# Four expert layers: tokens moving past stationary first weights, instead of weights moving past stationary tokens

**Trace summary.** How to read it: one execution, slowest core, us unless ns; L and a number is a source line. 1 busy time by engine, 2 the same in 40 slices (tenths; PEclk the granted TensorE clock), 3 DMA queues, 4 the chain that set the end, 5 groups by cost and what they waited for, 6 DMA issues and landing times.

```text
span 2095.3 us, 21760 instructions
## 1 busy us (share of the span) xinstructions
PE 1584.9 (76%) x6178; PEld 1052.4 (50%) x6179; DVE 1007.1 (48%) x1867; ACT 698.8 (33%) x1220; POOL 328.0 (16%) x384
## 2 busy tenths in 40 slices
PE   5877549999995788766677664896489964776894
PEld 2554445767673545433334224464457742365782
DVE  3233352222224546439999995444533343255552
ACT  2233322333333464243433412232223323112442
POOL 0000002222211000000000000463044400004660
PEclk9877559999997799877878876898589977867997
DMA  8000051110102000123333325124411120111223
GB/s 287 1 0 0 9 192 36 33 35 31 35 20 88 0 0 1 78 94 101 102 118 94 111 70 201 63 86 128 161 58 63 61 95 27 28 40 59 89 82 128
DMA packets 91429, 152.07 MB, mean 73 GB/s; under 512 B 22701, under 2 KB 70510, under 8 KB 90222
## 3 DMA queue, kind: packets, MB, share of 16 engines
q1 hardware_dynamic: 74062, 107.66, 15.5%
q0 software_dynamic: 15744, 43.01, 6.3%
q10 hardware_dynamic: 1568, 0.71, 0.1%
HBM read 116.45 MB, written 34.90 MB: 72 GB/s over the span
## 4 chain that ended last, share of the span: by engine, by line
PE 59%; DVE 19%; DVEq 7%; ACT 6%; DMA 3%; issue 3%; SPq 1%; ACTq 1%; POOL 0%; POOLq 0%
PE PS L843 13%; PE PS L864 11%; DVE W L2137 7%; DVEq L2135 4%; PE PS L852 4%; PE PS L464 3%; PE PS L203 3%; PE PS L839 3%; PE PS L1302 2%; PE PS L793 2%; PE PS L862 2%; PE PS L825 2%; PE PS L505 2%; DMA W<-rows_y 2%; DVE W L2131 1%
## 5 line engine op out<-in xcount | busy, mean ns | idle before, releaser
L756 POOL DMA_INDIRECT S<-rows_x,SOURCE x164 | 158.9, 969 | 1268.4 <-DVE SOURCE L1029 1198.4
L843 PE MATMUL PS<-W,S 128*128 x624 | 295.9, 608 | 6.4 <-DVE S L1034 3.6
L864 PE MATMUL PS<-W,S 128*128 x1092 | 254.9, 380 | 0.4 <-DVE S L1059 0.4
L2028 PE MATMUL PS<-W,WS 128*128 128x512 f32 x256 | 163.6, 798 | 94.0 <-DVE W L2140 94.0
L1034 DVE COPY S<-PS 128x256 f32<-128x256 f32 x164 | 69.6, 424 | 318.0 <-PE PS L825 318.0
L760 POOL DMA_INDIRECT rows_y<-S,TARGET x164 | 161.2, 983 | 379.5 <-DVE S L1057 226.8
L864 PEld LDWEIGHTS PS<-W,S 128*128 128x128 f32 x1092 | 198.8, 191 | 23.0 <-issue 1.0
L843 PEld LDWEIGHTS PS<-W,S 128*128 128x128 f32 x624 | 120.6, 195 | 111.3 <-issue 105.8
L1137 ACT ACTIVATE S<-PS 128x512 f32<-128x512 f32 (+1 forms) x125 | 66.3, 530 | 282.6 <-PE PS L843 199.4
L2028 PEld LDWEIGHTS PS<-W,WS 128*128 128x128 f32 x256 | 62.9, 258 | 186.7 <-DVE W L2140 111.1
L2137 DVE TENSOR_TENSOR_SCAN W<-W 128x2048 f32<-128x2048 f32 x32 | 141.6, 4424 | 2.4
(11 more groups left out here) (411 smaller groups left out, 2382.4 us busy)
## 6 DMA issues: line engine op xcount, KB each, us to landing
W<-in_w SPq DMA_DIRECT2D x2, 8192.0 KB, 25.1
W<-rows_y SPq DMA_DIRECT2D x32, 512.0 KB, 7.4
W<-in_w SPq DMA_DIRECT2D x4, 4096.0 KB, 13.0
W<-rows_bc SPq DMA_DIRECT2D x32, 512.0 KB, 5.0
WS<-rows_bc SPq DMA_DIRECT2D x32, 512.0 KB, 4.1
rows_x<-S SPq DMA_DIRECT2D x16, 512.0 KB, 5.8
W<-in_w SPq DMA_DIRECT2D x2, 2048.0 KB, 18.6
S<-rows_x,SOURCE POOLq DMA_INDIRECT x164, 2.8
```

Of the source, the lines that this page charges most:

```text
L756: pool.indirect_dma_start(xc[j % DEPTH], None, k.dram["rows_x"], bass.IndirectOffsetOnAxis(k.SOURCE[:, j:j + 1], 0)).then_inc(xc_loaded[j ...
L843: mm = nc.tensor.matmul(up_bank(s)[:, b * 512:(b + 1) * 512], xct[:, ct, :], w1[:, ct, bass.ds(e, 1), b * 512:(b + 1) * 512], start=ct == ...
L864: mm = nc.tensor.matmul(out[:, 0:CH], ht[s][:, f, :], w2[:, bass.ds(e, 1), f, :], start=f == 0, stop=f == inner - 1)
L2028: mm = nc.tensor.matmul(bank(ct), ident, h_all[g % 2][:, ct, n % group, :], start=False, stop=n == states - 1)
```

**Timings so far.**

| what | value |
|---|---|
| median of 3 runs | 2097.25 us (2097.19 to 2098.65) |
| the profiled execution | 2097.15 us |
| its span | 2095.3 us |
| PE (TensorE) busy | 1584.9 us (76%), 6178 records |
| PEld (weight load, overlaps PE) busy | 1052.4 us (50%) |
| DVE (VectorE) busy | 1007.1 us (48%) |
| ACT (ScalarE) busy | 698.8 us (33%) |
| POOL (GpSimd) busy | 328.0 us (16%) |
| L852, the transposes of hidden values | 734 records, 107.8 us, 274 ns each |
| L843, up products of layers 1, 4, 5 | 624 records, 295.9 us, 608 ns each |
| L864, down products of layers 1, 4, 5 | 1092 records, 254.9 us, 380 ns each |
| L1047, VectorE's copies of turned hidden values | 125 records, 75.6 us |
| ScalarE's table loads at L1137 | 61 records, 78.3 us |

**Computes.**

```python
# layer 1: 8 experts, hidden 1024
logits = jnp.einsum('bsd,ed->bse', x, gate_w)
probs = jax.nn.softmax(logits, axis=-1)
topk_probs, topk_idx = jax.lax.top_k(probs, TOP_K)
oh = jax.nn.one_hot(topk_idx, NUM_EXPERTS, dtype=x.dtype)
h = jnp.einsum('bsd,fed,bske->bskf', x, w1, oh)
h = h + jnp.take(b1, topk_idx, axis=0)
h = jax.nn.gelu(h)
y = jnp.einsum('bskf,def,bske->bskd', h, w2, oh)
y = y + jnp.take(b2, topk_idx, axis=0)
out = jnp.sum(y * topk_probs[..., None], axis=-2)
```

**Modification.** The up product swaps its operands: a 128 x 128 block of the first weight is stationary and the 128 tokens of `xct` move, so the hidden values come out already turned. Turning hidden values, `h`, VectorE's copies of hidden values and their semaphores are gone; ScalarE (in layer 4 with VectorE's gate product after it) writes `ht` straight from PSUM. VectorE copies each chunk's first weight (2048, 1024, 1024 and 512 values per partition in layers 1, 4, 5 and 7) out of `W` into a buffer at a fixed address, one buffer in layer 1 and two in the others. The down product follows one step behind in layer 1 and two steps behind in the others, and ScalarE's loop over the chunks is written out.

```diff
--- before.py
+++ after.py
@@ -648,7 +648,10 @@
     chunks = chunk_count(n)
     memory = layer == 7
     inner = {1: 8, 4: 2, 5: 4, 7: 4}[layer]
-    up_banks = hidden // 512
+    width = 256 if memory else hidden
+    blocks = 4 if memory else hidden // P
+    behind = 1 if layer == 1 else 2
+    ahead_w = 1 if layer == 1 else 2
     act_fn = {1: ACT.Gelu_apprx_tanh, 4: ACT.Gelu, 5: ACT.Silu, 7: ACT.Gelu}[layer]
     eps = k.eps6 if layer == 4 else k.eps5
     gate_w = k.gates[{1: 0, 4: 1, 5: 2, 7: 3}[layer]]
@@ -688,8 +691,8 @@
     query_sum = tile_counts.rearrange("p n t -> p (n t)")
     xc = [at_work.take(CH) for _ in range(DEPTH)]
     xct = at_work.take(CT, P)
-    h = [hidden_bufs.take(inner * P) for _ in range(2)]
-    ht = [hidden_bufs.take(inner, P) for _ in range(2)]
+    ht = [hidden_bufs.take(inner, P) for _ in range(2 * behind)]
+    up_w = [hidden_bufs.take(CT, width) for _ in range(ahead_w)]
     y = [at_work.take(CH) for _ in range(DEPTH)]
     mix = [at_end.take(TT, CH) for _ in range(2)]
     mix_t = [at_end.take(CT, UNIT) for _ in range(2)]
@@ -706,12 +709,12 @@
     moved = Count(k, "moved", 1) if memory else None
 
     act_done = Count(k, "act_done", chunks if layer == 4 else 0)
-    xct_psum, xct_ready, up_done, h_ready, ht_psum, ht_ready, down_done, y_ready = (
-        Count(k, name, chunks) for name in ("xct_psum", "xct_ready", "up_done", "h_ready", "ht_psum", "ht_ready", "down_done", "y_ready"))
+    xct_psum, xct_ready, w_ready, up_done, ht_ready, down_done, y_ready = (
+        Count(k, name, chunks) for name in ("xct_psum", "xct_ready", "w_ready", "up_done", "ht_ready", "down_done", "y_ready"))
     uses = [len(range(q, chunks, DEPTH)) for q in range(DEPTH)]
     xc_loaded, y_stored = ([Count(k, f"{name}{q}", uses[q] * 16) for q in range(DEPTH)] for name in ("xc_loaded", "y_stored"))
-    turns = (chunks - DEPTH + 1) // DEPTH
-    last_steps = range(turns * DEPTH + 2, chunks + 2)
+    turns = (chunks - DEPTH) // DEPTH
+    last_steps = range(turns * DEPTH + 2, chunks + behind)
 
     results_loaded = [Count(k, f"results_loaded{u}", 2 * 16) for u in range(UNITS)]
     scaled, mix_ready, turned = Count(k, "scaled", UNITS), Count(k, "combined", UNITS), Count(k, "turned", UNITS)
@@ -727,9 +730,13 @@
         else:
             sp.dma_start(w2.rearrange("p e f d -> p (e f) d"), tiled(k.dram[f"w2_{layer}"])).then_inc(loaded, 16)
 
-    def up_bank(s):
-
-        return k.PS[:, 1:3, :].rearrange("p a b -> p (a b)") if layer == 1 else bank(1 + s)
+    def up_block(s, f):
+
+        return k.PS[:, 1 + s * (blocks // 4) + f // 4, f % 4 * P:(f % 4 + 1) * P]
+
+    def up_part(s, first, count):
+
+        return bank(1 + s)[:, first * P:(first + count) * P].rearrange("p (f n) -> p f n", n=P)
 
     def sync(sp):
         for u in range(UNITS):
@@ -759,7 +766,7 @@
             pool.wait_ge(y_ready.sem, y_ready(j + 1))
             pool.indirect_dma_start(k.dram["rows_y"], bass.IndirectOffsetOnAxis(k.TARGET[:, j:j + 1], 0), y[j % DEPTH], None).then_inc(y_stored[j % DEPTH].sem, 16)
 
-        lag = DEPTH + 2
+        lag = DEPTH + behind
         for j in range(chunks + lag):
             if j < chunks:
                 gather(j)
@@ -828,40 +835,29 @@
         def step(j, q, at):
             s = q % 2
             if at < chunks:
-                e = expert(j)
                 pe.wait_ge(xct_ready.sem, xct_ready(j + 1))
-                if layer == 1 and at >= 1:
-                    pe.wait_ge(h_ready.sem, h_ready(j))
-                elif layer != 1 and at >= 2:
-                    pe.wait_ge(h_ready.sem, h_ready(j - 1))
-                if memory:
-                    for ct in range(CT):
-                        mm = nc.tensor.matmul(up_bank(s)[:, ct * 256:(ct + 1) * 256], xct[:, ct, :], w1[:, ct, bass.ds(e, 1), :], start=True, stop=True)
-                else:
-                    for b in range(up_banks):
-                        for ct in range(CT):
-                            mm = nc.tensor.matmul(up_bank(s)[:, b * 512:(b + 1) * 512], xct[:, ct, :], w1[:, ct, bass.ds(e, 1), b * 512:(b + 1) * 512], start=ct == 0, stop=ct == CT - 1)
+                pe.wait_ge(w_ready.sem, w_ready(j + 1))
+                if at >= 2:
+                    pe.wait_ge(ht_ready.sem, ht_ready(j - 1))
+                for f in range(blocks):
+                    for ct in ([f // 2] if memory else range(CT)):
+                        at_w = f % 2 if memory else f
+                        mm = nc.tensor.matmul(up_block(s, f), up_w[q % ahead_w][:, ct, at_w * P:(at_w + 1) * P], xct[:, ct, :], start=memory or ct == 0, stop=memory or ct == CT - 1)
                 mm.then_inc(up_done.sem, 1)
             if at + 1 < chunks:
                 turn_rows(j + 1, (q + 1) % DEPTH)
-            if 1 <= at <= chunks:
-                pe.wait_ge(h_ready.sem, h_ready(j))
-                if at >= 2:
-                    pe.wait_ge(ht_ready.sem, ht_ready(j - 1))
-                for f in range(inner):
-                    mm = nc.tensor.transpose(k.PS[:, 3 + f // 4, (f % 4) * P:(f % 4 + 1) * P], h[1 - s][:, f * P:(f + 1) * P], ident)
-                mm.then_inc(ht_psum.sem, 1)
-            if at >= 2:
-                e = expert(j - 2)
-                pe.wait_ge(ht_ready.sem, ht_ready(j - 1))
-                if at >= 4:
-                    pe.wait_ge(y_ready.sem, y_ready(j - 3))
-                out = bank(5 + s)
+            if at >= behind:
+                e = expert(j - behind)
+                hidden_at = (q - behind) % (2 * behind)
+                pe.wait_ge(ht_ready.sem, ht_ready(j - behind + 1))
+                if at >= behind + 2:
+                    pe.wait_ge(y_ready.sem, y_ready(j - behind - 1))
+                out = bank(5 + (q - behind) % 2)
                 for f in range(inner):
                     if memory:
-                        mm = nc.tensor.matmul(out[:, f * 64:(f + 1) * 64], ht[s][:, f, :], w2[:, f, bass.ds(e, 1), :], start=True, stop=True)
+                        mm = nc.tensor.matmul(out[:, f * 64:(f + 1) * 64], ht[hidden_at][:, f, :], w2[:, f, bass.ds(e, 1), :], start=True, stop=True)
                     else:
-                        mm = nc.tensor.matmul(out[:, 0:CH], ht[s][:, f, :], w2[:, bass.ds(e, 1), f, :], start=f == 0, stop=f == inner - 1)
+                        mm = nc.tensor.matmul(out[:, 0:CH], ht[hidden_at][:, f, :], w2[:, bass.ds(e, 1), f, :], start=f == 0, stop=f == inner - 1)
                 mm.then_inc(down_done.sem, 1)
 
         turn_rows(0, 0)
@@ -1033,18 +1029,15 @@
             dve.wait_ge(xct_psum.sem, xct_psum(j + 1))
             V.tensor_copy(xct.rearrange("p t n -> p (t n)"), bank(0)[:, 0:CH]).then_inc(xct_ready.sem, 1)
 
-        def make_hidden(j, s):
-            if layer == 1:
-                dve.wait_ge(up_done.sem, up_done(j + 1))
-                V.tensor_copy(h[s], up_bank(s)).then_inc(h_ready.sem, 1)
-            elif layer == 4:
-                dve.wait_ge(act_done.sem, act_done(j + 1))
-                V.tensor_tensor(h[s], h[s], up_bank(s)[:, inner * P:], ALU.mult).then_inc(h_ready.sem, 1)
-
-        def copy_hidden(j, s):
-            if layer != 1:
-                dve.wait_ge(ht_psum.sem, ht_psum(j + 1))
-                V.tensor_copy(ht[s].rearrange("p f n -> p (f n)"), bank(3)[:, 0:inner * P]).then_inc(ht_ready.sem, 1)
+        def bring_weights(j, q, first):
+            e = dve.value_load(k.EXPERT[0:1, bass.ds(j, 1)], min_val=0, max_val=n - 1)
+            if not first:
+                dve.wait_ge(up_done.sem, up_done(j - ahead_w + 1))
+            V.tensor_copy(up_w[q % ahead_w], w1[:, :, bass.ds(e, 1), :].rearrange("p t a f -> p t (a f)")).then_inc(w_ready.sem, 1)
+
+        def gate_hidden(j, q):
+            dve.wait_ge(act_done.sem, act_done(j + 1))
+            V.tensor_tensor(ht[q % (2 * behind)], ht[q % (2 * behind)], up_part(q % 2, inner, inner), ALU.mult).then_inc(ht_ready.sem, 1)
 
         def copy_out(j, q, first):
             s = q % 2
@@ -1059,16 +1052,18 @@
                 V.tensor_copy(y[q], bank(5 + s)[:, 0:CH]).then_inc(y_ready.sem, 1)
 
         def step(j, q, at):
-            s = q % 2
             if at + 1 < chunks:
                 copy_in(j + 1)
-            if 1 <= at <= chunks:
-                copy_hidden(j - 1, 1 - s)
-            if at < chunks:
-                make_hidden(j, s)
-            if at >= 2:
-                copy_out(j - 2, (q - 2) % DEPTH, at < DEPTH + 2)
-
+            if at + ahead_w < chunks:
+                bring_weights(j + ahead_w, (q + ahead_w) % DEPTH, False)
+            if layer == 4 and at < chunks:
+                gate_hidden(j, q)
+            if at >= behind:
+                copy_out(j - behind, (q - behind) % DEPTH, at < DEPTH + behind)
+
+        dve.wait_ge(loaded, 2 * 16)
+        for j in range(ahead_w):
+            bring_weights(j, j, True)
         copy_in(0)
         for j in range(DEPTH + 2):
             step(j, j % DEPTH, j)
@@ -1125,23 +1120,17 @@
 
```

(20 more changed lines are left out.)

**Effect.** New time over old: 0.971, so faster.

The kernel after takes 2037.2 us, the median of 4 runs (2026.77 to 2044.84), against 2097.22 us for the kernel before in the same session (2097.19 to 2098.65): a ratio of 0.971, 95% interval 0.966 to 0.976, or 60 us less. The profiled execution took 2044.84 us, so it is the slowest of the four, and its span is 2043.0 us.

The account below looks back on a forecast made before the run. TensorE's record rate was taken to set the pace in the expert loops; savings of 30, 6, 14 and 5 us made 55, less 3 for loop starts, giving 2045 us, 8 times in 10 between 2028 and 2070.

Parts of the forecast that it names:

- TensorE paces layers 1, 4 and 5, and a removed transpose is worth 0.11 us: Expert loops: TensorE sets the pace; removing 8, 2 and 4 transposes per chunk saves 30, 6 and 14 us net.
- Up products of 128 moving tokens, each with its own weight load, run at the rate of the load, 0.11 us: Layer 1's up product: load and 128 columns overlap, so 32 records cost about 3.55 us a chunk.
- the case on the other side: Up products: load and product don't overlap, about 0.19 us each; kernel takes about 2240 us; slower was given 0.08.
- The extra cost of the shorter products: Up products in 128-token records: 0.1 us more a chunk in layer 1, about 0.07 in layers 4 and 5.
- The weight copy fits into VectorE's time: Layer 1: copying 2048 values takes about 2.4 us, ending 3.1 us after up, inside roughly 3.6 us; tight, but holds.
- ScalarE's table loads are off the path: Expert loops: ScalarE's table loads were off the path; no saving was counted for them.
- Layer 7 saves 0.1 us per chunk, 5 us, since GpSimd is nearly full: Layer 7's loop: GpSimd occupied 14.41 us with gaps between 16 calls, so 0.1 of 0.4 us counted, 5 us.
- What layer 7 can save is the 0.45 us of its four transposes, as far as GpSimd lets it: Layer 7's loop: four removed transposes free 0.45 us of TensorE per chunk, of which GpSimd lets 0.1 count.
- Nothing outside the loops moves, but for 3 us at their starts: Outside the four expert loops: only 3 us given back, for the starts of the loops.

**Why the prediction was right, and where it was wrong.**

The main cause of the measured outcome, 2037.2 us in place of 2097.2: in three of the four expert loops TensorE was busy without a gap, and the change took 8, 2 and 4 transposes per chunk out of it. With as many transposes put back as mere work, those loops grew by 34.4, 8.1 and 16.2 us, 58.7 together, where the change had saved 30.3, 8.4 and 14.2, 52.9 together. The fourth loop, layer 7, lost 16.6 us and is held by GpSimd after the change; with four transposes per chunk put back it grew by 0.3 us alone. In the kernel before, its up products waited for TensorE's sequencer, and taking that wait away was worth 17.9 us by itself.

- *TensorE paces layers 1, 4 and 5, and a removed transpose is worth 0.11 us.* Right. Predicted 30, 6 and 14 us; measured 30.3, 8.4 and 14.2. (0.8 us in 39 chunks, the working behind the 30, is 31.) Put back, a transpose cost 34.4 / (39 x 8) = 0.11 us. In layer 1 the prediction saw TensorE busy for 274.33 us of 280; that window ran past the end of the loop, and from 340 to 630 us it is 290.00 of 290.
- *Up products of 128 moving tokens, each with its own weight load, run at the rate of the load, 0.11 us.* Right: 32 of them took 3.73 us with their tail, against 3.60 for the 8 long ones. Load and product overlap, and the case on the other side, in which they don't and the kernel takes about 2240 us, did not come. (Its 1.7 us a chunk goes with 0.19 us for a record in all, not for its load and its product each.) The extra cost of the shorter products was counted as 0.1 us a chunk in layer 1 and 0.07 in layers 4 and 5, about 9 us in all; the difference between transposes put back and time saved leaves 5.8.
- *The weight copy fits into VectorE's time.* Right, with a wrong size: a copy of 2048 values per partition was taken for 2.4 us, from a copy out of PSUM, and took 1.23 us out of SBUF (1024 values took 0.69 us out of SBUF and 1.21 out of PSUM). So it wasn't tight either. Cut to 8 columns the copies saved 0.7 us in layer 1, nothing in layers 4 and 5 and 2.0 us in layer 7.
- *ScalarE's table loads are off the path.* Right: with ScalarE's loop written out alone 76 loads went and the kernel took 0.998 of its time (0.995 to 1.001); with it rolled again in the changed kernel the time was 2038.3 us, as without.
- *Layer 7 saves 0.1 us per chunk, 5 us, since GpSimd is nearly full.* This is the step that failed: it lost 16.6 us. The size came from one window of 20 us with 16 GpSimd calls, the fullest of its neighbours. Over 80 us of the loop (1920 to 2000) there were 54 calls and 52.63 us of busy time; with 0.30 us around each call that is 68.8 of 80 us. A gather (0.97) and a scatter (0.99) with their gaps need 2.56 us, while a chunk took 80 / 27 = 2.96, so there were 0.4 us to be had, not 0.1. After the change it was 62 calls and 61.13 + 62 x 0.30 = 79.7 of 80 us: now GpSimd is the limit. 0.35 us a chunk were gained (16.6 / 47), where 0.1 had been counted.
- *What layer 7 can save is the 0.45 us of its four transposes, as far as GpSimd lets it.* Not shown. With the transposes put back the loop stayed at 126.6 us. The kernel before let TensorE stand for 32.4 us in this loop ahead of the up products, while its sequencer read the expert's number and set addresses. With the up products at a fixed address and no read, and all transposes kept, the loop fell from 142.9 to 125.0 us; with the read kept, to 130.1. In the kernel after, whose up products read a fixed buffer, the wait ahead of them is gone, but the number is still read for the down products, and TensorE stands idle for 25.5 us ahead of those. With GpSimd at its limit this costs nothing that can be seen: with the transposes put back it is 2.0 us, and the loop is as long. Whether the transposes alone, removed with the up products' read and register addresses kept, would also have brought layer 7 to GpSimd's limit was not tried. An estimate from the rows above: 2.96 - 4 x 0.11 = 2.52 us a chunk, just under GpSimd's 2.56, if the wait ahead of up had stayed as it was.
- *Nothing outside the loops moves, but for 3 us at their starts.* Wrong in the profiled execution, in which the stretch ahead of layer 1's loop was 15.8 us longer. In layer 0 the same groups of 32 products took 6.88 us instead of about 4 in six cases of eight, against one of eight in the profiled execution of before, at a granted clock of 0.50 where it was 0.89 in a fast group. The loops alone would have given 2097 - 69.5 = 2028 us, which is where two of the four runs lie (2026.8 and 2030.4); the other two (2044.0 and 2044.8) lie 15 us above. The predicted 2045 us was thus near the measured 2037.2 partly because an underestimate in layer 7 and a slower layer 0 offset each other.

That the change slows layer 0 is neither shown nor ruled out. Of the 12 executions of the kernel after and of its two variants without the transposes (ScalarE's loop rolled, weight copies cut short), six took 2043 to 2048 us and six 2022 to 2032. The kernel before took 2118 us in three of 26 later executions and 2106 and 2109 us in two, and the profiled run of the kernel before with only ScalarE's loop written out took 2111.94 us with six slow groups, the longest of its eleven executions by 13 us. The profiled executions of the other five experiments had between one and six slow groups of eight. So long executions were more frequent with the changed kernel, but with the transposes put back none came in four. Why one execution has a fast layer 0 and another a slow one stays open. The page "TensorE: Matmul & The Clock Gate" of the Trainium skill, Part 1, states that the throttled clock is the default, that activity releases it, and that the point of transition varies between runs of one kernel; the two levels and the difference between runs are seen here.

**What to carry to other kernels.**

When TensorE is busy without a gap, count its records at the rate at which they follow each other: choosing the operand that stays so that the product comes out turned removes whole transposes, and shorter moving operands cost next to nothing as long as the load keeps up (0.11 us each here). A stationary block that depends on a register can be copied to a fixed address by an engine with time to spare, and that also takes the register work out of TensorE's sequencer ahead of those products. Where the products are short this can decide: in the unchanged kernel, fixing the addresses and dropping the read took layer 7's loop from 142.9 to 125.0 us with all its transposes in place. Before a gain is capped by another engine, measure that engine's calls over many steps, not over one window, and measure loops one by one, as an untouched stage can move the total by some 15 us from one execution to the next.

**What the runs showed of the hardware that was not expected.**

- A float32 copy from SBUF to SBUF took 1.23 us for 2048 values per partition and 0.69 us for 1024, while 1024 out of PSUM took 1.21 us. The Trainium skill's page "VectorE: DVE Perf Modes", section "Mode 2×_2P", says that such a copy uses both read ports and gives two results per cycle, and that PSUM as a source rules this out; the trace agrees.
- GpSimd's gathers took 1.27 us in the median in layer 4 with those copies in the loop and 0.97 us with the copies cut short. The Trainium skill's page "DMA: Bandwidth & Descriptors", section "SWDGE vs HWDGE vs iDMA", says that VectorE locks GpSimd out of the SBUF state that holds the descriptor rings while it runs in a two-port mode; the run with short copies agrees.
- A register read from SBUF by TensorE's sequencer took 0.30 us, and the arithmetic after it 0.15 us in the median. How much of it TensorE waited for depended on the work ahead. In layer 7 of the changed kernel it sat idle for 25.5 us ahead of the down products, and for 2.0 us with four transposes put in between; in the kernel before, where down's eight short products come right ahead of up, it sat idle for 32.4 us ahead of up.
